# Ring relays for pairs of gather groups in a graph network kernel with attention

## The chip, the cores and the metric

The program runs on one core of a Trainium2 chip. The metric is the device time of one execution in microseconds; lower is better. TensorE is called PE here, VectorE DVE, ScalarE ACT, GpSimd POOL and SyncE SP, as in the profile.

## The reference, cut to what matters

There are 6250 nodes with 256 features, and 106250 edges sorted by their target (100000 random ones and a loop for each node). Three relational convolutions are followed by one attention layer; a layer norm with relu stands ahead of each of the two parts.

```
for l in range(3):                                   # W_rel: 3 x 8 x 256 x 256
    xr  = einsum('nd,rde->rne', x, W_rel[l])
    agg = segment_sum(xr[edge_type, src], dst, 6250)
    x   = relu(agg + x @ W_root[l] + bias[l])

h  = x @ Wv + bv ; q = h @ wq + bq ; k = h @ wk + bk
c  = leaky_relu(q[src] + k[dst], 0.2)
ex = exp(c - segment_max(c, dst)[dst])
out = segment_sum(h[src] * (ex / segment_sum(ex, dst)[dst])[:, None], dst)
```

## The kernel before, in words

The 6250 nodes are 49 tiles of 128. A table in HBM holds for each node and type its transformed row (1 KB); the attention uses a table `h_table` with 260 columns. Loops are handled apart, and the other 100000 edges lie in order of their targets in 792 **chunks** of 128. Tile i of targets begins at chunk s_i and reads the 18 chunks s_i to s_i + 17. The reference's draw gives s_0 to s_48 = 0, 16, 31, 47, 63, 79 and so on to 774: from tile to tile 14 to 17 chunks, 16.16 on the average, so two neighbours share one or two chunks.

There are four passes over all 792 chunks, one for each convolution (l = 0, 1, 2) and one for the attention. In a pass POOL issues 792 indirect DMAs ("gathers", line 590), each of which brings the 128 rows of one chunk into a slot of a **ring** of 40 slots in SBUF. Four gathers are a **group**; the ring holds ten groups, so group n goes where group n - 10 was.

SP carries the ring's accounts in `relay` (line 714). For each group in order it waits until the group's 16 x 4 DMA counts are there (`landed`, line 718) and increments `in_order` (719). Then it looks at the group eight back (`LAG`): from the table `need` it takes how many **pieces** must have been added before that group is free, waits for `added` (729) and increments `released` (730). POOL waits for `released` ahead of the first gather of each group from the eleventh on (588). SP does all that in one line of program: while it waits for a group to come free, it passes on no landing.

A tile's 18 chunks are five pieces: chunks 0 to 3, 4 to 7, 8 to 11, 12 to 15, and 16 with 17. For each piece the planned number of groups (`plan`, piece ends computed at 450 to 452 and 961) is the value of `in_order` that the piece waits for.

- In the convolutions PE adds the pieces of a tile (`sum_tile`, 1617): pieces 0 and 1 of tile i, then in passes 0 and 1 the table of tile i - 1 (`next_table`, 1637), then pieces 2 to 4, then `turn_sum`. Each piece increments `added`.
- In the attention, PE's `attend(i)` (1749) works on two tiles in one loop over pieces c: it turns the weights of tile i (1700), adds piece c - 1 of tile i (1744), and turns the scores of piece c of tile i + 1 (1694). DVE has to put the gathered `q` of tile i + 1 into the masks before (`lower_piece`, 1169, which waits for `in_order`), ACT and DVE make the leaky score (1426, 1114), DVE the largest of each piece (1190) and of the tile (1204, 1206, `neg_max`). The exponentials of a tile (1459, ACT) begin when its `neg_max` is there, for the whole tile at once; then weights are turned on PE, copied by ACT (1465), and the piece is added, which frees slots of the ring.

Of the kernel before, what the change touches and what calls it, by code (L numbers as in the profile page):

```python
# [19 lines left out]
def gnn_program(nc, x, src, dst, etype, w_rel, w_root, bias, wv, bv, wq, bq, wk, bk, out):  # L20
    N, D = x.shape
    E = src.shape[0]
    L, R = w_rel.shape[0], w_rel.shape[1]
    K = D // P
    NT = (N + P - 1) // P
# [24 lines left out]
    GROUP = 4  # L50
    CH = -(-NCH // (2 * GROUP)) * 2 * GROUP
    GROUPS = CH // GROUP
    RINGS = 10
    RING = GROUP * RINGS
    MEAN = -(-(E - N) * P // N)
    SLOTS = -(-(MEAN + P) // P) + 1
    HELD = SLOTS + 1
    PIECES = -(-HELD // GROUP)
    LAG = 8
    AT_ONCE = 7  # L60
    RELEASES = GROUPS - RINGS
    HALF = GROUPS // 2
    STEP = min(SLOTS, (CH - SLOTS) // NT)
    FARB = -(-RUN // HELD)
# [3 lines left out]
    BATCH = 16  # L68
    PARTED = 1
    assert SLOTS <= CH and HELD + 2 * GROUP <= RING and HALF <= P and NCH == CH <= COLS and 0 < FAR_PAD  # L70
    assert PIECES == -(-SLOTS // GROUP)
    assert (SLOTS + GROUP - 2) // GROUP + 1 <= LAG < RINGS and PIECES >= 3
    assert 1 < KM and FIRST_BLOCKS * P <= 512
    PAD_DST = 1e6
    RINGS_PAST = CH // RING
# [7 lines left out]
    def uses(g):  # L83
        return -(-(GROUPS - g) // RINGS)
# [13 lines left out]
    with ctx:  # L98
# [3 lines left out]
        def sem(name):  # L102
            return ctx.enter_context(nc.semaphore(name))

        def sems(name, n):
            return [sem(f"{name}{k}") for k in range(n)]
# [75 lines left out]
        def slot(s, width=HROW):  # L182
            return ring[:, s * HROW:s * HROW + width]
# [3 lines left out]
        def room(rows, cols, dt=F32):  # L187
            part = ring[0:rows, at[0]:at[0] + cols]
            at[0] += cols
            return part if dt == F32 else part.bitcast(dt)  # L190
# [14 lines left out]
        piece_end = room(1, PIECES)  # L205
        piece_ends, piece_ends_i = (room(1, NT * PIECES, of).rearrange("p (t c) -> p t c", c=PIECES) for of in (F32, I32))
# [12 lines left out]
        CREDIT = 1  # L219
# [45 lines left out]
        landed = sems("landed", RINGS)  # L265
        in_order = sem("in_order")
        added = sem("added")
        released = sem("released")
# [34 lines left out]
        def settle(eng, *values):  # L303
            for value in values:
                if not isinstance(value, int):
                    eng.lower_val(value)
            eng.wait_ge(consts_ready, CONSTS)
# [17 lines left out]
        def pieces_done(l, tile):  # L325

            return CREDIT + (l * NT + tile + 1) * PIECES
# [11 lines left out]
        AT_MOST_PIECES = (1 << (NT * PIECES).bit_length()) - 1  # L339
# [32 lines left out]
        plan_rows = plan[:, :].rearrange("p (t s) -> p t s", s=PLAN)  # L372
# [35 lines left out]
        def _(pool):  # L408
# [9 lines left out]
            def step(instruction):  # L418
                steps[0] += 1
                instruction.then_inc(prep_step, 1)  # L420
                pool.wait_ge(prep_step, steps[0])
# [25 lines left out]
                           allow_small_or_imprecise_dtypes=True))  # L447
            step(pool.iota(slot_number, [[1, SLOTS]], base=0, channel_multiplier=0,
                           allow_small_or_imprecise_dtypes=True))
            step(pool.iota(piece_end, [[GROUP, PIECES]], base=2 * GROUP - 1, channel_multiplier=0,  # L450
                           allow_small_or_imprecise_dtypes=True))
            step(pool.memset(piece_end[:, PIECES - 1:PIECES], float(SLOTS - 1 + GROUP)))
            step(pool.iota(limit, [[GROUP, 2]], base=GROUP - 1, channel_multiplier=2 * GROUP,
                           allow_small_or_imprecise_dtypes=True))
            step(pool.iota(five, [[PIECES, NT]], base=0, channel_multiplier=0, allow_small_or_imprecise_dtypes=True))
# [23 lines left out]
            m, row = KEPT // P, KEPT % P  # L479
# [102 lines left out]

            def gather_pass(l, table, width):
                if l:
                    pool.wait_ge(in_order, l * GROUPS)
                for n in range(GROUPS):
                    if n >= RINGS:
                        pool.wait_ge(released, l * RELEASES + n - RINGS + 1)
                    for c in range(GROUP * n, GROUP * (n + 1)):
                        pool.indirect_dma_start(  # L590
                            slot(c % RING, width), None, table,
                            bass.IndirectOffsetOnAxis(ap=code[:, c:c + 1], axis=0)).then_inc(landed[n % RINGS], 16)
# [44 lines left out]
        def _(sp):  # L637
# [76 lines left out]
            def relay(l):  # L714

                counts = []
                for n in range(GROUPS):
                    sp.wait_ge(landed[n % RINGS], 16 * GROUP * (l * uses(n % RINGS) + n // RINGS + 1))
                    sp.sem_inc(in_order, 1)
                    m = n - LAG  # L720
                    if 0 <= m < RELEASES:
                        if m % BATCH == 0:
                            end = min(m + BATCH, GROUPS)
                            _, counts = nc.values_load_multi_w_load_instructions(
                                need[0:1, m:end], engines=[sp.engine], min_val=1, max_val=NT * PIECES,
                                skip_runtime_bounds_check_because="counts of pieces, largest over the tiles")
                        value = (counts[m % BATCH] & AT_MOST_PIECES) + (CREDIT + l * NT * PIECES)
                        settle(sp, value)
                        sp.wait_ge(added, value)
                        sp.sem_inc(released, 1)  # L730
# [18 lines left out]
        def _(dve):  # L749
# [208 lines left out]

            def plan_sums():
                dve.wait_ge(plan_marked, 3)  # L960
                nc.vector.tensor_scalar(plan_rows[:, :, SLOTS:SLOTS + PIECES], piece_ends_i, GROUP.bit_length() - 1, None,
                                        ALU.arith_shift_right).then_inc(plan_reduced, 1)
                nc.vector.tensor_reduce(rounds, passed, AX.X, ALU.add).then_inc(plan_reduced, 1)
                nc.vector.tensor_reduce(need_f, need_sum, AX.X, ALU.max).then_inc(need_reduced, 1)
# [99 lines left out]
            def sum_and_normalise(i, j, b, last=False):  # L1064
                settle(dve, pieces_done(L - 1, i))
                dve.wait_ge(added, pieces_done(L - 1, i))
                nc.vector.tensor_tensor(summed[:, :], sum_ps[b][:, 0:D], root[:, i, :], ALU.add  # L1067
                                        ).then_inc(summed_ready, 1)
                dve.wait_ge(summed_ready, i + 1)
                dve.wait_ge(x_loaded[b], 16 * (j + 1))  # L1070
                nc.vector.scalar_tensor_tensor(root[:, i, :], summed[:, :], 0.0, x_tile[:, b, :], ALU.max, ALU.add
                                               ).then_inc(residual_ready, 1)
                settle(dve, i + 1)
                dve.wait_ge(residual_ready, i + 1)
                statistics(root[:, i, :], NT + i)
                normalise(root[:, i, :], L * USES[b] + j, b)
                if last:
                    dve.wait_ge(in_order, L * GROUPS)
                    nc.vector.tensor_scalar(code[:, :], code[:, :], R.bit_length() - 1, None, ALU.arith_shift_right
                                            ).then_inc(code_shifted, 1)  # L1080

# [87 lines left out]
            def lower_piece(where, j, b, c):  # L1169

                slots, groups = where
                settle(dve, L * GROUPS + groups[c])
                dve.wait_ge(others_ready[b], PIECES * j + c + 1)
                dve.wait_ge(in_order, L * GROUPS + groups[c])
                if c == PIECES - 1:
                    dve.wait_ge(own_loaded[b], 16 * (j + 1))
                for s in slots_of(c):
                    source = ring[:, bass.ds(slots[s] + D, 1)] if s < SLOTS else own_rows[:, b, D:D + 1]
                    last = nc.vector.tensor_scalar(masks[:, b, s, :], masks[:, b, s, :], -FAR, source, ALU.mult, ALU.add)
                last.then_inc(masked[b], 1)  # L1180
# [342 lines left out]
        def _(pe):  # L1523
# [93 lines left out]
            def sum_tile(l, where, j, b, pieces=range(PIECES)):  # L1617
                slots, groups = where
                use = l * USES[b] + j
                if l == 0 and pieces[0] == 0:  # L1620
                    pe.wait_ge(features_loaded[b], 16 * (use + 1))
                    for k in range(K):
                        nc.tensor.matmul(sum_ps[b][:, 0:D], first_T[:, b, k, :], first_root[:, k, :],  # L1623
                                         start=(k == 0), stop=False)
                for c in pieces:
                    settle(pe, l * GROUPS + groups[c])
                    pe.wait_ge(mask_ready[b], PIECES * use + c + 1)
                    pe.wait_ge(in_order, l * GROUPS + groups[c])
                    for s in gathered(c):
                        last = nc.tensor.matmul(sum_ps[b][:, 0:D], masks[:, b, s, :], at_offset(slots[s]),  # L1630
                                                start=(s == 0 and l > 0), stop=(s == SLOTS - 1))
                    last.then_inc(added, 1)
# [158 lines left out]
```

## Time and profile before

| | us |
|---|---|
| median of 3 runs | 4443.56 (4443.05 to 4451.2) |
| span of the profiled execution | 5279.0 |
| busy: PE, POOL, ACT, DVE | 3562.7, 3082.0, 2197.4, 1645.5 |
| first gathers of the four passes begin | 370.5, 1594.0, 2781.7, 3950.0 |
| last gather begins | 5241.2 |

The profiled execution is one with the profiler on; its span is 19% over the median of the runs. Busy time is the union of an engine's instructions; "idle before" is put down to what ended it, "remote" where the semaphore came but nothing that could have sent it ended just then, "issue" where the trace shows no wait.

### The profile page before, as it was taken

The page shows a single profiled execution, that of the slowest core. Times are in us where ns is not written, and L with a number is a line of the kernel's source. Part 1 is how long each engine was busy: PE and PEld are TensorE (multiplying, and loading weights), DVE is VectorE, ACT ScalarE, POOL GpSimd, SP SyncE. Part 2 cuts the span into 40 slices and gives each one's busy share as a digit, 9 for nine tenths or more (in the row PEclk, how much of TensorE's full clock was granted, in tenths as well). Part 3 has the DMA queues.
Part 4 walks back from the last instruction along what each step waited for, and adds up shares of the span by engine and source line. Part 5 has one row for each costly group of instructions (what it writes and reads, how often), then busy time and mean ns, then how long its engine had stood idle before and what let it go on. Part 6 is the DMA issues. An engine that isn't in the chain of part 4 may idle for free.

```text
span 5279.0 us, 56334 instructions
## 1 busy us (share of the span) xinstructions
PE 3562.7 (67%) x12674; PEld 2487.8 (47%) x12674; DVE 1645.5 (31%) x4423; ACT 2197.4 (42%) x6033; POOL 3082.0 (58%) x3322
## 2 busy tenths in 40 slices
PE   9986878787784777777784545555545566666656
PEld 4444555455552545444553334433434455555445
DVE  4533333333431212212121111111113444454444
ACT  2332334344333444334433333333334555565555
POOL 1145666666646666666646666666645555566554
PEclk9997888888896888888896777777776777887778
DMA  6554555555544444444433333333323333333332
GB/s 210 196 195 131 190 173 191 176 187 183 188 156 126 138 132 138 132 138 130 140 125 104 102 102 106 103 103 104 103 81 87 88 91 86 95 103 97 87 88 76
DMA packets 241011, 684.11 MB, mean 130 GB/s; under 512 B 60504, under 2 KB 112308, under 8 KB 215988
## 3 DMA queue, kind: packets, MB, share of 16 engines
q0 software_dynamic: 153360, 421.67, 27.9%
q10 hardware_dynamic: 57240, 186.43, 9.5%
q1 hardware_dynamic: 30092, 72.34, 3.8%
q8 instruction: 128, 2.10, 0.2%
q14 instruction: 191, 1.56, 0.1%
HBM read 504.62 MB, written 175.58 MB: 129 GB/s over the span
## 4 chain that ended last, share of the span: by engine, by line
PE 36%; another core or an unknown queue 29%; ACT 14%; issue 13%; DVE 6%; ACTq 1%; DVEq 0%; DMA 0%; SPq 0%
PE bank L1544 15%; PE sum_ps L1630 11%; ACT masks L1449 5%; PE sum_ps L1744 4%; ACT masks L1355 4%; PE bank L1700 2%; DVE root L806 2%; PE bank L1694 2%; ACT wide L1426 2%; ACT masks L1363 1%; PE turn_ps L1529 1%; PE sum_ps L1623 1%; ACT stage L1465 1%; ACT stage L1262 1%
## 5 line engine op out<-in xcount | busy, mean ns | idle before, releaser
L590 POOL DMA_INDIRECT ring<-table,code x2376 | 2258.3, 950 | 1324.9 <-issue 725.7
L1630 PE MATMUL sum_ps<-ring,masks 128*128 x5292 | 1404.4, 423 | 220.3 <-issue 208.5
L1630 PEld LDWEIGHTS sum_ps<-ring,masks 128*128 128x128 f32 x5292 | 1124.9, 215 | 473.6 <-issue 292.5
L1544 PE MATMUL bank<-wide,xT 128*128 128x512 f32 (+1 forms) x2744 | 1124.1, 564 | 1.4 <-ACT xT L1253 1.4
L590 POOL DMA_INDIRECT ring<-h_table,code x792 | 751.4, 949 | 576.7 <-SPq L730 326.5
L1355 ACT ACTIVATE masks<-node_row,local 128x128 f32<-128x128 f32 x2646 | 788.0, 388 | 24.8 <-issue 10.8
L1544 PEld LDWEIGHTS bank<-wide,xT 128*128 128x128 f32 x2744 | 515.1, 190 | 556.3 <-issue 544.9
L1744 PE MATMUL sum_ps<-ring,stage 128*128 x1764 | 525.5, 448 | 323.4 <-ACT stage L1465 163.1
L1253 ACT ACTIVATE xT<-turn_ps 128x256 f32<-128x256 f32 x196 | 75.6, 386 | 1461.2 <-remote 710.5
L1744 PEld LDWEIGHTS sum_ps<-ring,stage 128*128 128x128 f32 x1764 | 381.4, 229 | 391.2 <-issue 337.6
L1262 ACT COPY stage<-bank 128x512 f32<-128x512 f32 x441 | 242.5, 585 | 647.1 <-remote 436.2
L1671 PE MATMUL bank<-wide,xT 128*128 128x256 f32 x196 | 96.9, 646 | 500.8 <-ACT xT L1253 459.4
L806 DVE SCALAR_TENSOR_TENSOR root<-bank,loops,root 128x256 f32<-128x256 f32 x686 | 330.9, 482 | 221.8 <-ACT stage L1262 102.3
L806 DVE SCALAR_TENSOR_TENSOR root<-bank,loops,bias_row 128x256 f32<-128x256 f32 x98 | 47.4, 484 | 1095.3 <-ACT stage L1262 731.8
L1529 PE MATMUL turn_ps<-ident,z 128*128 128x128 f32 x392 | 97.1, 337 | 427.0 <-DVE z L1039 258.8
L1363 ACT ACTIVATE masks<-masks 128x512 f32<-128x512 f32 (+1 forms) x735 | 364.8, 572 | 0.9 <-remote 0.6
L1426 ACT ACTIVATE wide<-bank,low_key 128x512 f32<-128x512 f32 (+1 forms) x245 | 163.4, 667 | 452.6 <-remote 224.1
L1114 DVE SCALAR_TENSOR_TENSOR wide<-bank,key,wide 128x512 f32<-128x512 f32 (+1 forms) x245 | 176.8, 722 | 554.8 <-ACT wide L1426 335.3
L1067 DVE TENSOR_TENSOR stage<-sum_ps,root 128x256 f32<-128x256 f32 x49 | 20.8, 425 | 929.4 <-remote 897.0
L1671 PEld LDWEIGHTS bank<-wide,xT 128*128 128x128 f32 x196 | 55.0, 310 | 521.5 <-ACT xT L1253 471.1
L1529 PEld LDWEIGHTS turn_ps<-ident,z 128*128 128x128 f32 x392 | 52.3, 162 | 514.3 <-DVE z L1039 297.5
L1449 ACT ACTIVATE masks<-node_row,local 128x128 f32<-128x128 f32 x931 | 281.9, 393 | 0.0
(218 smaller groups left out, 2497.4 us busy)
## 6 DMA issues: line engine op xcount, KB each, us to landing
table<-stage ACTq DMA_DIRECT2D x96, 1024.0 KB
back<-table ACTq DMA_DIRECT2D x49, 1024.0 KB
table<-stage SPq DMA_DIRECT2D x48, 1024.0 KB
ring<-table,code POOLq DMA_INDIRECT x2376
ring<-h_table,code POOLq DMA_INDIRECT x792
h_table<-stage ACTq DMA_DIRECT2D x49, 130.0 KB
back<-h_table ACTq DMA_DIRECT2D x49, 130.0 KB
features<-xT SPq DMA_DIRECT2D x49, 128.0 KB, 4.0
```

The costliest lines, as they stand in the source:

```text
L590: pool.indirect_dma_start(slot(c % RING, width), None, table, bass.IndirectOffsetOnAxis(ap=code[:, c:c + 1], axis=0)).then_inc(landed[n % ...
L806: nc.vector.scalar_tensor_tensor(root[:, i, :], bank[t // 2][:, t % 2 * D:(t % 2 + 1) * D], loop_weight(i, t), root[:, i, :] if t else bia ...
L1114: return nc.vector.scalar_tensor_tensor(part, score_ps[c % 2][:, 0:part.shape[1]], key[:, bass.ds(i, 1)], part, ALU.add, ALU.max)
L1262: nc.scalar.copy(stage[:, b, 512 * q:512 * (q + 1)], bank[q][:, :]).then_inc(evacuated[q], 1)
L1355: instruction = nc.scalar.activation(masks[:, b, s, :], node_row[:, :], ACT.Abs, scale=-1.0, bias=local[:, bass.ds(i, 1), s])
L1363: nc.scalar.activation(part, part, ACT.Relu, scale=-1.0, bias=1.0).then_inc(mask_ready[b], 1)
L1426: return nc.scalar.activation(part, score_ps[c % 2][:, 0:part.shape[1]], ACT.Identity, scale=SLOPE, bias=low_key[:, bass.ds(i, 1)])
L1449: last = nc.scalar.activation(masks[:, b, s, :], node_row[:, :], ACT.Abs, scale=-1.0, bias=local[:, bass.ds(i, 1), s])
L1529: last = nc.tensor.transpose(turn_ps[:, k, :], z[:, b, k * P:(k + 1) * P], ident[:, :])
L1544: last = nc.tensor.matmul(bank[q][:, 0:width], xT[:, b, k, :], weights[:, k, 512 * q:512 * q + width], start=(k == 0), stop=(k == K - 1))
L1630: last = nc.tensor.matmul(sum_ps[b][:, 0:D], masks[:, b, s, :], at_offset(slots[s]), start=(s == 0 and l > 0), stop=(s == SLOTS - 1))
L1744: last = nc.tensor.matmul(sum_ps[b][:, 0:D], attn_slot(s), at_offset(where[0][s]) if s < SLOTS else own_rows[:, b, 0:D], start=(s == 0), s ...
```

## The change

SP's unit becomes a pair of groups, eight gathers. It waits for both groups to land, increments `in_order` once, and releases a pair at a time, the third pair back (`LAG = 3` pairs, six groups). POOL waits for `released` ahead of every second group. The planned values of `in_order` are divided by eight in place of four. Gathers, sums and their order on POOL, PE, DVE and ACT stay.

```diff
-    LAG = 8
+    RELAYED = 2
+    RELAY = RELAYED * GROUP
+    RELAYS = GROUPS // RELAYED
+    LAG = 3
     AT_ONCE = 7
-    RELEASES = GROUPS - RINGS
+    RELEASES = (GROUPS - RINGS) // RELAYED
...
-            step(pool.iota(piece_end, [[GROUP, PIECES]], base=2 * GROUP - 1, channel_multiplier=0,
+            step(pool.iota(piece_end, [[GROUP, PIECES]], base=GROUP - 1 + RELAY, channel_multiplier=0,
...
                 for n in range(GROUPS):
-                    if n >= RINGS:
-                        pool.wait_ge(released, l * RELEASES + n - RINGS + 1)
+                    if n >= RINGS and n % RELAYED == 0:
+                        pool.wait_ge(released, l * RELEASES + (n - RINGS) // RELAYED + 1)
                     for c in range(GROUP * n, GROUP * (n + 1)):
...
-                for n in range(GROUPS):
-                    sp.wait_ge(landed[n % RINGS], 16 * GROUP * (l * uses(n % RINGS) + n // RINGS + 1))
+                for k in range(RELAYS):
+                    for n in range(RELAYED * k, RELAYED * (k + 1)):
+                        sp.wait_ge(landed[n % RINGS], 16 * GROUP * (l * uses(n % RINGS) + n // RINGS + 1))
                     sp.sem_inc(in_order, 1)
-                    m = n - LAG
-                    if 0 <= m < RELEASES:
+                    m = RELAYED * (k - LAG)
+                    if 0 <= m < RELAYED * RELEASES:
...
-                        value = (counts[m % BATCH] & AT_MOST_PIECES) + (CREDIT + l * NT * PIECES)
+                        value = (counts[m % BATCH + RELAYED - 1] & AT_MOST_PIECES) + (CREDIT + l * NT * PIECES)
                         settle(sp, value)
                         sp.wait_ge(added, value)
                         sp.sem_inc(released, 1)
...
-                    settle(pe, l * GROUPS + groups[c])
+                    settle(pe, l * RELAYS + groups[c])
                     pe.wait_ge(mask_ready[b], PIECES * use + c + 1)
-                    pe.wait_ge(in_order, l * GROUPS + groups[c])
+                    pe.wait_ge(in_order, l * RELAYS + groups[c])
```

On SP, in the middle of the first pass, a relay before is one wait for one group's landing (`landed7`), for `added` of an earlier group, and the next value:

```order
L306 REGISTER_ALU [waits consts_ready,added,landed7]
L306 REGISTER_ALU
L724 TENSOR_LOAD need [waits consts_ready,added,landed8]
L306 REGISTER_ALU x2
L306 REGISTER_ALU [waits consts_ready,added,landed9]
```

With the change the same place waits for two groups each time (line numbers are three or four higher):

```order
L309 REGISTER_ALU [waits consts_ready,added,landed0,landed1]
L309 REGISTER_ALU
L728 TENSOR_LOAD need [waits consts_ready,added,landed2,landed3]
L309 REGISTER_ALU x2
L309 REGISTER_ALU [waits consts_ready,added,landed4,landed5]
```

SP's steps are half as many. On POOL, at the beginning of the attention's pass, the 40 gathers of an empty ring go out, then each four wait for one `released`:

```order
L590 DMA ring<-h_table,code 128x260 [waits in_order]
L590 DMA ring<-h_table,code 128x260 x39
L590 DMA ring<-h_table,code 128x260 [waits released]
L590 DMA ring<-h_table,code 128x260 x3
L590 DMA ring<-h_table,code 128x260 [waits released]
```

With the change each eight do:

```order
L593 DMA ring<-h_table,code 128x260 [waits in_order]
L593 DMA ring<-h_table,code 128x260 x39
L593 DMA ring<-h_table,code 128x260 [waits released]
L593 DMA ring<-h_table,code 128x260 x7
L593 DMA ring<-h_table,code 128x260 [waits released]
```

Every second wait of POOL is gone, and the ones that are left ask for eight slots at once.

## Rows read from the trace of the kernel before

**Rows 1.** The page's head and part 1: busy us, share, instructions.
```profile
span 5279.0 us, 56334 instructions
...
PE 3562.7 (67%) x12674; PEld 2487.8 (47%) x12674; DVE 1645.5 (31%) x4423; ACT 2197.4 (42%) x6033; POOL 3082.0 (58%) x3322
```

**Rows 2.** Line 590, the gathers: ns min/median/max, first and last start in us.
```profile
L590 POOL DMA_INDIRECT ring<-table,code x2376: 941/949/1199, 370.5 to 3913.1; - x198
L590 POOL DMA_INDIRECT ring<-h_table,code x792: 941/949/1058, 3950.0 to 5241.2; - x198
```

**Rows 3.** Windows between the passes, POOL: us, busy, PEclk, DMA share, GB/s.
```profile
1543.20:1594.00 50.80, 0.00 (x0) 0.94 0.24 90
...
sum 128.90, POOL 0.00; mean POOL 0.00
```

**Rows 4.** Waits of the whole trace: us in total, times, longest.
```profile
DVE stage L1067 <- remote: 897.0, 44, 74.7
POOL ring L590 <- SPq L730: 842.4, 298, 23.2
```

**Rows 5.** Timeline of POOL: the last gather of a group, the first of the next.
```profile
4119.56 0.94 POOL L590 DMA_INDIRECT ring<-h_table,code  x1 [0.30 <-issue]
4120.81 0.95 POOL L590 DMA_INDIRECT ring<-h_table,code  x1 [0.30 <-issue]
```

**Rows 6.** Line 719, SP's `in_order`, from 4119 to 4124: starts.
```profile
L719 SPq EVENT_SEMAPHORE  x1: 17/17/17, 4122.4 to 4122.4; - x1
```

**Rows 7.** Line 1206, once a tile: tiles 2 to 11, 21 to 29, 47 and 48.
```profile
L1206 DVE TENSOR_SCALAR neg_max<-top,far_max x10: 214/214/215, 4051.1 to 4303.8; 128x1 f32<-128x1 f32 x10
...
L1206 DVE TENSOR_SCALAR neg_max<-top,far_max x9: 212/214/215, 4572.3 to 4762.6; 128x1 f32<-128x1 f32 x9
...
L1206 DVE TENSOR_SCALAR neg_max<-top,far_max x2: 214/214/214, 5241.3 to 5259.9; 128x1 f32<-128x1 f32 x2
```

**Rows 8.** Waits of ACT from 4051 to 4304.
```profile
ACT wide L1426 <- remote: 56.6, 18, 6.1
...
ACT stage L1465 <- remote: 19.5, 9, 3.5
```

**Rows 9.** Waits of ACT from 4572 to 4763.
```profile
ACT stage L1465 <- remote: 22.2, 11, 2.8
...
ACT wide L1426 <- remote: 18.5, 8, 4.0
```

**Rows 10.** Timeline, tile 47's first and third piece: start, us, then the instruction.
```profile
5241.26 0.21 DVE L1206 TENSOR_SCALAR neg_max<-top,far_max 128x1 f32<-128x1 f32 x1
...
5241.56 0.72 ACT L1459 ACTIVATE wide<-wide,neg_max 128x512 f32<-128x512 f32 x1 [0.68 <-issue]
...
5243.69 0.56 ACT L1465 COPY stage<-bank 128x512 f32<-128x512 f32 x1
...
5246.36 2.85 PE L1744 MATMUL sum_ps<-ring,stage 128*128 x8
...
5252.53 1.89 PE L1744 MATMUL sum_ps<-ring,stage 128*128 x8
```

**Rows 11.** Timeline: tile 4's `neg_max`, and POOL let go by its first piece.
```profile
4107.24 0.21 DVE L1206 TENSOR_SCALAR neg_max<-top,far_max 128x1 f32<-128x1 f32 x1
...
4115.80 0.95 POOL L590 DMA_INDIRECT ring<-h_table,code  x1 [6.28 <-SPq L730]
```

**Rows 12.** Timeline: tile 48's last piece, from the masks to `neg_max`.
```profile
5252.70 0.48 DVE L1179 TENSOR_SCALAR masks<-masks,ring 128x128 f32<-128x128 f32 x2 [0.30 <-issue]
...
5253.10 0.28 DVE L1179 TENSOR_SCALAR masks<-masks,back 128x128 f32<-128x128 f32 x1
...
5256.75 0.49 PE L1694 MATMUL bank<-ident,masks 128*128 128x128 f32 x3
...
5257.34 0.58 ACT L1426 ACTIVATE wide<-bank,low_key 128x384 f32<-128x384 f32 x1 [1.33 <-PE bank L1694]
...
5259.92 0.21 DVE L1206 TENSOR_SCALAR neg_max<-top,far_max 128x1 f32<-128x1 f32 x1
```

More of the change, by code:

```diff
@@ L71, in gnn_program @@
     assert PIECES == -(-SLOTS // GROUP)
-    assert (SLOTS + GROUP - 2) // GROUP + 1 <= LAG < RINGS and PIECES >= 3
+    assert GROUPS % RELAYED == RINGS % RELAYED == 0 and (SLOTS + GROUP - 1 + RELAY - 1) // RELAY <= LAG < RINGS // RELAYED and PIECES >= 3
     assert 1 < KM and FIRST_BLOCKS * P <= 512
@@ L449, in _ @@
                            allow_small_or_imprecise_dtypes=True))
-            step(pool.iota(piece_end, [[GROUP, PIECES]], base=2 * GROUP - 1, channel_multiplier=0,
+            step(pool.iota(piece_end, [[GROUP, PIECES]], base=GROUP - 1 + RELAY, channel_multiplier=0,
                            allow_small_or_imprecise_dtypes=True))
-            step(pool.memset(piece_end[:, PIECES - 1:PIECES], float(SLOTS - 1 + GROUP)))
+            step(pool.memset(piece_end[:, PIECES - 1:PIECES], float(SLOTS - 1 + RELAY)))
             step(pool.iota(limit, [[GROUP, 2]], base=GROUP - 1, channel_multiplier=2 * GROUP,
@@ L584, in gather_pass @@
                 if l:
-                    pool.wait_ge(in_order, l * GROUPS)
+                    pool.wait_ge(in_order, l * RELAYS)
                 for n in range(GROUPS):
-                    if n >= RINGS:
-                        pool.wait_ge(released, l * RELEASES + n - RINGS + 1)
+                    if n >= RINGS and n % RELAYED == 0:
+                        pool.wait_ge(released, l * RELEASES + (n - RINGS) // RELAYED + 1)
                     for c in range(GROUP * n, GROUP * (n + 1)):
@@ L960, in plan_sums @@
                 dve.wait_ge(plan_marked, 3)
-                nc.vector.tensor_scalar(plan_rows[:, :, SLOTS:SLOTS + PIECES], piece_ends_i, GROUP.bit_length() - 1, None,
+                nc.vector.tensor_scalar(plan_rows[:, :, SLOTS:SLOTS + PIECES], piece_ends_i, RELAY.bit_length() - 1, None,
                                         ALU.arith_shift_right).then_inc(plan_reduced, 1)
@@ L1077, in sum_and_normalise @@
                 if last:
-                    dve.wait_ge(in_order, L * GROUPS)
+                    dve.wait_ge(in_order, L * RELAYS)
                     nc.vector.tensor_scalar(code[:, :], code[:, :], R.bit_length() - 1, None, ALU.arith_shift_right
@@ L1171, in lower_piece @@
                 slots, groups = where
-                settle(dve, L * GROUPS + groups[c])
+                settle(dve, L * RELAYS + groups[c])
                 dve.wait_ge(others_ready[b], PIECES * j + c + 1)
-                dve.wait_ge(in_order, L * GROUPS + groups[c])
+                dve.wait_ge(in_order, L * RELAYS + groups[c])
                 if c == PIECES - 1:
```

## The prediction, made before the changed kernel was run

> **What bounds the kernel now.** I read the page's first part, then the gathers by their line, the windows between the passes, the waits, and last the timeline of single attention tiles.
>
> POOL is busy 3082.0 us of a span of 5279.0 [rows 1], nearly all of it in 3168 gathers of 949 ns [rows 2]. Between two gathers lie 0.30 us more, so one takes 1.25 us; the reader should see that the first gather of a group, which waits for `released`, comes after the same 0.30 us as the others [rows 5]. From this comes a sum that says more than the shares: the first gather begins at 370.5 [rows 2], 3168 x 1.25 = 3960, POOL stands for 128.9 us between the passes [rows 3], and 5279.0 - 5241.2 - 1.25 = 36.6 follow the last gather [rows 1, 2]. That is 4496 us. The runs have 4443.56, less than this chain. So in the runs POOL has practically no idle time inside a pass and gathers a little faster (from 4443.56 - 536 = 3907 us over 3168: 1.233 us). At 16.16 chunks a tile is given out every 19.9 us (20.2 by the profile); I use 20.0.
>
> The profiled execution is 835 us longer, and its waits show by what: POOL stood 842.4 us for `released` [rows 4], because PE's semaphores came late; DVE's line 1067 alone stood 897.0 us for one that nothing in the trace had just sent ("remote") [rows 4]. In the attention a tile takes 252.7 / 9 = 28.1 us in one stretch and 190.3 / 8 = 23.8 in another [rows 7]. ACT's remote idle time in them is (56.6 + 19.5) / 9 = 8.5 and (22.2 + 18.5) / 8 = 5.1 us a tile [rows 8, 9]; without it both are near 19, and the last step, in which this idle time is absent, takes 18.6 [rows 7]. So I take it that in the runs an attention tile would need about 19 us, and POOL's pace of 20.0 decides, in all four passes.
>
> **The change part by part.** *Steps taken away.* 396 increments and waits for landings, and 376 for `released`, fall away on SP, and half of POOL's waits. POOL's gap ahead of a waiting gather is the same 0.30 us [rows 5], so a wait that is met costs POOL nothing. SP's steps lie beside POOL's 5 us for each group. Value 0; bounds: 0, and a gain of 0.3 us at each of 198 group ends in four passes if they were on the path, which the row excludes for POOL.
>
> The Trainium skill ("TensorE: Matmul & The Clock Gate", "The cost: per-tile semaphore tail") has a rule that speaks for the change: increments serialize, about 26 ns each, and a single one at the end is enough. An estimate by that page's figure: 772 increments x 26 ns = 20 us, a time of 4423. It is stated for increments by matmuls; the trace bears it out only if SP's line of increments ends a wait, and the equal gaps say that it does not where POOL keeps up.
>
> *Landings seen in pairs.* A group's landing reaches `in_order` 4122.4 - 4120.50 = 1.9 us after its last gather [rows 5, 6]. With pairs the first group of a pair is passed on one group, 5.0 us, later. In the convolutions a tile then ends up to 5.0 us later than its data, but every tile does, and POOL still sets the pace: the ring's ten groups are more than the six that a tile touches and the two in flight. The 5.0 us come back only at the end of a pass, where PE still has a tile and its table to do before the next pass can gather [rows 3]. Tile 47 ends in chunk 777, the first group of its pair, so it ends 5.0 us late in the first two passes; in the third there is no table behind it. I take 2 x 5 = 10 us; bounds 0 (PE makes it good) and 3 x 5 = 15.
>
> *Slots freed in pairs.* This is the term that counts. Before, group n waits for group n - 10 alone. Now the pair k waits for both groups of pair k - 5, and it takes eight gathers until its first chunk may be used. In the convolutions one tile is in the ring at a time and nothing closes. In the attention two are: `attend(i)` frees tile i's slots while tile i + 1's scores, up to chunk s_i+1 + 17, must be complete for its `neg_max`. If that chunk lies in the pair that takes the place of the pair with chunk s_i, a ring closes: tile i's `neg_max`, its first piece added, the slots free, eight gathers, landing, the last piece of tile i + 1 scored, its `neg_max`. Chunks 33 or 34 on from s_i are in the fifth pair after it only if s_i is 7 in a pair (or 6 with a step of 17). Counted over the reference's draw this holds for 15 of the 48 steps (to tiles 3 to 11, 40, 41, 43, 44, 46, 47). With single groups the tenth group would have to be reached, and 3 + 34 = 37 is less than 40: it holds for none, so the path isn't in the trace of before, but all its parts are.
>
> From `neg_max` to POOL's restart it is 4115.80 - 4107.45 = 8.35 us in a tile where POOL stood for just this [rows 11]. In the tile without remote idle time: exponential, turn, copy, and the first piece's sum ends at 5246.36 + 2.85 = 5249.21, 7.7 after 5241.47 [rows 10], with 0.3 for SP and POOL 8.0. I take 8.2. Eight gathers take 7 x 1.25 + 0.95 = 9.7 [rows 2, 5], landing and `in_order` 1.9 [rows 5, 6]. From the last piece's landing to `neg_max` there are the masks, 5253.38 - 5252.70 = 0.7, and from the score's turn to `neg_max` 5260.13 - 5256.75 = 3.4 [rows 12], with 0.2 for two waits 4.3.
>
> Sum 8.2 + 9.7 + 1.9 + 4.3 = 24.1 us against 20.0: 4.1 us x 15 = 62 us. Bounds: if the attention's tiles took 23.8 in the runs too, as in the quicker stretch [rows 7], 0.3 x 15 = 4 us; with the shortest tile, 18.6, 5.5 x 15 = 83. I take 62 because the sum of the runs leaves no room for 23.8. POOL can't make it good afterwards, since its own pace is the bound.
>
> *The shorter lag.* SP now holds back a landing until pair k - 4 is free (before: group n - 9). So the last piece of tile i + 1 is shown only after piece 1 or 2 of tile i is added. In the tile without remote idle time the third piece's sum ends at 5252.53 + 1.89 = 5254.42, 13.0 us after `neg_max` [rows 10]; with 0.4 for SP and the 4.3 this ring takes 17.7, less than 20. Value 0; if each of 47 tiles were 1 us over, 47 us.
>
> Sum: 62 + 10 = 72 us. On the profiled execution that is 5279 to about 5351; on the median 4443.56 to 4516.
>
> **The rivals.**
> First, the attention is not paced by POOL in the runs. If its tiles take 22 to 23.8 us there and the other passes less, the closed ring adds 4 to 32 us, with the 10 some 28: about 4472. For it: the spacing in the trace [rows 7]. Against: the remote idle time inside it [rows 8, 9].
>
> Second, the lag binds as well. DVE's `lower_piece` stands in line before leaky scores of earlier pieces, so a landing held back stops these too. At 1 to 2 us in each of 47 tiles beside the 72: 4563 to 4610. For it: SP stands in one line for landings and sums, and POOL's 842.4 us were waits for SP [rows 4]; against it the 17.7 us above.
>
> Third, and on the other side, it becomes faster. Pair k may be gathered once pair k - 2 has landed; before, group n needed group n - 2. If landings are slow, POOL can now run on where it stood, and SP does half the steps. It decides only if POOL stands in the runs for a landing. Price: at the most the 0.3 us of SP and POOL at the 298 places where POOL stood [rows 4], 89 us, at a quarter of them 22: 4421. Against: the sum of 4496 leaves no such places.
>
> Fourth, no change. The ring closes, but the scores of the last piece come late enough in `attend` anyway: 4444 to 4452.
>
> **How the numbers follow.** The forecast has 0.62, with its own range of 4485 to 4550 (bounds of the 4.1 us, 2.9 to 5.5, and of the 10); the first rival 0.13, the second 0.10, the third 0.07, the fourth 0.08. A difference under 0.2%, some 9 us, can't be told from none here. So slower 0.62 + 0.13 + 0.10 = 0.85, same 0.08, faster 0.07. The range leaves out the third and fourth rivals and the upper half of the second: 4460 to 4575.
>
> **What the profile of the changed kernel would show.** 396 `in_order` and 376 `released` on SP; gathers of 0.95 us with 0.30 between them as before. The lengths of the first three passes unchanged within 10 us. In the attention, a wait of POOL for `released` in the middle of each tile from 3 to 11, longer than the 6.28 us of before [rows 11], with eight gathers behind it, then the last piece's masks 2 us after the eighth; the spacing of `neg_max` up by about 4 us there, and not in tiles 12 to 39. Wrong would be: the spacing up everywhere (the second rival), or the convolution passes longer by tens of us, or the fifteen steps unchanged. If remote idle time falls in other places, the profiled spacing is worth less than the runs.

## The result and the profile after

The change made the kernel slower: 4534.81 us (median of 4 runs, 4531.57 to 4540.1) against 4445.94 for the kernel before beside it, a ratio of 1.0198 with a 95% interval of 1.0183 to 1.0212, or 88.9 us more.

The page's head of the changed kernel answers to [rows 1]; the last line is the chain of work that ended last, by engine:

```profile
span 4538.4 us, 54810 instructions
...
PE 3525.2 (78%) x12674; PEld 2444.0 (54%) x12674; DVE 1639.6 (36%) x4423; ACT 2187.7 (48%) x6033; POOL 3076.8 (68%) x3322
...
POOL 59%; issue 21%; PE 13%; DVE 3%; DMA 2%; ACT 1%; ACTq 0%; SPq 0%; DVEq 0%; POOLq 0%
```

No engine is busy for longer than before; 1524 instructions are gone. This span can't be set against the 5279.0 of [rows 1], an execution 19% over the runs, with hundreds of microseconds of waits that the trace puts down to nobody [rows 4]. So the kernel before was profiled a second time (first experiment below), and that profile stands beside the changed one here.

The gathers by their line, in the changed kernel: one still takes 0.95 us with 0.30 between two, as in [rows 2, 5], but POOL stands 94.9 us for `released` (line 734), in 33 places.

```profile
L593 POOL DMA_INDIRECT ring<-table,code x2376: 942/946/1192, 372.9 to 3400.6; - x198
L593 POOL DMA_INDIRECT ring<-h_table,code x792: 940/946/1062, 3424.5 to 4501.0; - x198
its engine sat idle before it (us, times) until:
  issue: 1003.1, 3133
  SPq L734: 94.9, 33
```

The same view of the kernel before, from its second profile:

```profile
L590 POOL DMA_INDIRECT ring<-table,code x2376: 940/946/1206, 370.4 to 3394.9; - x198
L590 POOL DMA_INDIRECT ring<-h_table,code x792: 942/946/1067, 3414.3 to 4409.5; - x198
its engine sat idle before it (us, times) until:
  issue: 999.5, 3146
...
  SPq L730: 13.7, 20
```

The reader should subtract: the attention's pass lasts 4501.0 - 3424.5 = 1076.5 us in place of 4409.5 - 3414.3 = 995.2, 81 us more, while the three convolutions with the gaps between them last 3027.7 in place of 3024.5. The time was lost in the attention.

Where in it, the lines of `neg_max` tell, once a tile as in [rows 7]: in the changed kernel tiles 2 to 11, then 12 to 39.

```profile
L1210 DVE TENSOR_SCALAR neg_max<-top,far_max x10: 214/214/215, 3501.6 to 3728.6; 128x1 f32<-128x1 f32 x10
...
L1210 DVE TENSOR_SCALAR neg_max<-top,far_max x28: 213/214/216, 3749.1 to 4307.5; 128x1 f32<-128x1 f32 x28
```

and before, tiles 2 to 11 and 12 to 38:

```profile
L1206 DVE TENSOR_SCALAR neg_max<-top,far_max x10: 211/214/215, 3486.8 to 3669.6; 128x1 f32<-128x1 f32 x10
...
L1206 DVE TENSOR_SCALAR neg_max<-top,far_max x27: 214/214/215, 3690.1 to 4222.6; 128x1 f32<-128x1 f32 x27
```

The nine steps to tiles 3 to 11 take 227.0 / 9 = 25.2 us in place of 182.8 / 9 = 20.3; from tile 12 on it is 558.4 / 27 = 20.7 against 532.5 / 26 = 20.5. Over all 48 steps, the fifteen that the prediction named take 24.5 to 26.1 us each, 379.1 in place of 306.0 together (+73.1); the other 33 take 2.9 more in sum.

In the nine steps POOL (its gathers from 3501.5 to 3728.7) stands for `released` nine times, 5.5 us each; the nine steps lost 44.2 us:

```profile
  SPq L734: 49.6, 9
  issue: 41.4, 136
```

One ring can be followed with the finger, from tile 5's `neg_max` to tile 6's, in the timeline of the changed kernel (start, length, engine, and in brackets the idle time ahead and its releaser):

```profile
3577.72 0.21 DVE L1210 TENSOR_SCALAR neg_max<-top,far_max 128x1 f32<-128x1 f32 x1
...
3582.38 3.00 PE L1748 MATMUL sum_ps<-ring,stage 128*128 x8
...
3585.68 0.94 POOL L593 DMA_INDIRECT ring<-h_table,code  x1 [5.21 <-SPq L734]
...
3594.42 0.94 POOL L593 DMA_INDIRECT ring<-h_table,code  x1 [0.30 <-issue]
...
3597.56 0.48 DVE L1183 TENSOR_SCALAR masks<-masks,ring 128x128 f32<-128x128 f32 x2 [7.74 <-SPq L723]
3597.96 0.28 DVE L1183 TENSOR_SCALAR masks<-masks,back 128x128 f32<-128x128 f32 x1
3598.15 0.75 DVE L1118 SCALAR_TENSOR_TENSOR wide<-bank,key,wide 128x512 f32<-128x512 f32 x1
...
3599.04 0.87 PE L1698 MATMUL bank<-ident,masks 128*128 128x128 f32 x3 [5.96 <-DVE wide L1118]
...
3602.60 0.21 DVE L1210 TENSOR_SCALAR neg_max<-top,far_max 128x1 f32<-128x1 f32 x1
```

`neg_max` ends at 3577.93; the first piece's sum ends at 3585.38; SP frees the pair and POOL restarts at 3585.68 (7.75 us). The eighth gather from there starts at 3594.42 and ends at 3595.36 (9.68). The last piece's masks wait for `in_order` until 3597.56 (2.20); PE turns the scores at 3599.04, and the next `neg_max` ends at 3602.81 (5.25). The sum is 24.88 us.

Between the passes (windows on POOL from the start of a pass's last gather to the next pass's first; the mark x1 or x2 is that last gather), the changed kernel and then the kernel before in its second profile, as in [rows 3]:

```profile
1363.30:1390.70 27.40, 0.95 (x1) 0.98 0.24 87
2379.30:2406.90 27.60, 0.99 (x2) 0.99 0.24 86
3400.60:3424.50 23.90, 0.99 (x2) 0.71 0.13 30
sum 78.90, POOL 2.93; mean POOL 0.98
```

```profile
1364.45:1388.80 24.35, 0.94 (x1) 0.99 0.27 98
2379.35:2401.75 22.40, 0.94 (x1) 1.00 0.32 106
3394.90:3414.30 19.40, 0.96 (x2) 0.76 0.16 26
sum 66.15, POOL 2.84; mean POOL 0.95
```

The gaps are 12.75 us longer together, and each of the three grew.

The account of the two profiles, 4538.4 - 4446.0 = 92.4: the fifteen steps +73.1, the other steps +2.9, the gaps +12.7, and +4.8 ahead of the attention's first `neg_max` (it comes 37.0 us after the pass's first gather, 32.2 before). The rest, -1.1, is the start (+2.5), the convolutions (-5.0) and the tail (+1.3).

### The profile page after: what moved, and what is told of

Read it like the earlier page. It is cut to its first block, busy times and chain, and to the rows that moved or that the text cites. A ratio compares the mean times of both kernels' runs of the same rounds, so it can differ in the third digit from the quotient of the medians.

```text
span 4538.4 us, 54810 instructions
## 1 busy us (share of the span) xinstructions
PE 3525.2 (78%) x12674; PEld 2444.0 (54%) x12674; DVE 1639.6 (36%) x4423; ACT 2187.7 (48%) x6033; POOL 3076.8 (68%) x3322
## 3 DMA queue, kind: packets, MB, share of 16 engines
q0 software_dynamic: 153360, 421.67, 32.2%
## 4 chain that ended last, share of the span: by engine, by line
POOL 59%; issue 21%; PE 13%; DVE 3%; DMA 2%; ACT 1%; ACTq 0%; SPq 0%; DVEq 0%; POOLq 0%
POOL ring L593 59%; PE bank L1548 7%; PE sum_ps L1748 3%; DMA ring<-h_table,code 2%; PE bank L1704 1%; DVE wide L1118 1%; PE bank L1698 1%; DVE chunk_max L1194 1%; PE sum_ps L1634 1%; ACT masks L1453 0%; PE turn_ps L1533 0%; DMA ring<-table,code 0%; DMA table<-stage 0%; ACT wide L1463 0%; DVE masks L1183 0%
## 5 line engine op out<-in xcount | busy, mean ns | idle before, releaser
L1634 PE MATMUL sum_ps<-ring,masks 128*128 x5292 | 1430.5, 429 | 572.1 <-SPq L723 554.3
L1548 PEld LDWEIGHTS bank<-wide,xT 128*128 128x128 f32 x2744 | 520.6, 192 | 562.8 <-issue 550.2
L1359 ACT ACTIVATE masks<-node_row,local 128x128 f32<-128x128 f32 x2646 | 788.0, 387 | 25.1 <-issue 11.1
L1748 PE MATMUL sum_ps<-ring,stage 128*128 x1764 | 501.5, 433 | 8.9 <-ACT stage L1469 8.9
L1183 DVE TENSOR_SCALAR masks<-masks,ring 128x128 f32<-128x128 f32 x882 | 195.1, 306 | 495.1 <-SPq L723 430.0
L1698 PE MATMUL bank<-ident,masks 128*128 128x128 f32 x931 | 173.4, 315 | 202.3 <-DVE wide L1118 135.6
L1071 DVE TENSOR_TENSOR stage<-sum_ps,root 128x256 f32<-128x256 f32 x49 | 20.8, 425 | 784.5 <-PE sum_ps L1634 784.5
L1704 PE MATMUL bank<-ident,wide 128*128 128x128 f32 x931 | 176.4, 320 | 121.0 <-ACT wide L1463 121.0
L1698 PEld LDWEIGHTS bank<-ident,masks 128*128 128x128 f32 x931 | 127.8, 163 | 258.2 <-issue 244.9
L1704 PEld LDWEIGHTS bank<-ident,wide 128*128 128x128 f32 x931 | 132.8, 167 | 144.1 <-issue 143.7
```

Source lines behind the costliest of these rows:

```text
L1359: instruction = nc.scalar.activation(masks[:, b, s, :], node_row[:, :], ACT.Abs, scale=-1.0, bias=local[:, bass.ds(i, 1), s])
L1548: last = nc.tensor.matmul(bank[q][:, 0:width], xT[:, b, k, :], weights[:, k, 512 * q:512 * q + width], start=(k == 0), stop=(k == K - 1))
L1698: last = nc.tensor.transpose(score_ps[c % 2][:, s % GROUP * P:(s % GROUP + 1) * P], masks[:, b, s, :], ident[:, :])
L1704: last = nc.tensor.transpose(attn_ps[c % 2][:, s % GROUP * P:(s % GROUP + 1) * P], scores[b][:, s * P:(s + 1) * P], ident[:, :])
L1748: last = nc.tensor.matmul(sum_ps[b][:, 0:D], attn_slot(s), at_offset(where[0][s]) if s < SLOTS else own_rows[:, b, 0:D], start=(s == 0), s ...
```

## The experiments

**The kernel before, a second profile.** No edit.

> The kernel before once more, unchanged, for a profile in which PE's semaphores don't come late. Theory (POOL paces all four passes): span 4440 to 4452 us, each pass from the first to the last gather within 10 us of 791 x 1.252 = 990 us, all steps of the attention 19 to 21 us but for those of 17 chunks, and no waits of tens of us put down to remote. First rival of the prediction (the attention is not paced by POOL): its pass takes 1050 us or more here too.

Measured: span 4446.0 us. The passes last 994.1, 990.6, 993.1 and 995.2 us, the steps 19.1 to 20.7 but for one of 22.2 (to tile 4, which is not one of 17 chunks). In the waits of the whole trace, the line that stood 897.0 us for "remote" in [rows 4] now stands for PE's sums, and POOL's 842.4 us are 13.7:

```profile
DVE stage L1067 <- PE sum_ps L1630: 780.6, 49, 30.0
...
POOL ring L590 <- SPq L730: 13.7, 20, 1.5
```

The first rival's tiles of 22 to 23.8 us are not there, and its pass of 1050 us or more is not either. But its premise, that POOL does not pace the attention, holds in a small measure. The gathers go out at their own pace (in the attention POOL stands 4.1 us for `released`), which is 774 / 48 = 16.1 chunks of 1.25 us, or 20.2 us a tile. `neg_max` comes every 20.5 us, and so falls behind its data. For tile 2 it begins 8.1 us after the last gather of the group that it needs, for tile 48 17.0 us after the pass's last gather (4409.5):

```profile
POOL ring L590 <- SPq L730: 4.1, 6, 0.9
...
3478.66 0.95 POOL L590 DMA_INDIRECT ring<-h_table,code  x1 [0.30 <-issue]
...
3486.78 0.21 DVE L1206 TENSOR_SCALAR neg_max<-top,far_max 128x1 f32<-128x1 f32 x1
...
L1206 DVE TENSOR_SCALAR neg_max<-top,far_max x49: 211/214/215, 3446.5 to 4426.5; 128x1 f32<-128x1 f32 x49
```

The chain of work that ended last says the same. From the attention's first gather to the end of the program, POOL's gathers are 12.1% of it in the kernel before and 38.8% in the changed kernel, where the closed rings bring them in:

```profile
by line: PE sum_ps L1744 21.7%; issue 18.8%; ACT masks L1449 12.6%; POOL ring L590 12.1%; PE bank L1694 8.8%; PE bank L1700 7.8%; ACT wide L1426 5.0%; DVE chunk_max L1190 3.1%; DVE wide L1114 2.8%; ACT stage L1465 1.9%; ACT wide L1459 1.5%;
```

```profile
by line: POOL ring L593 38.8%; issue 22.1%; PE sum_ps L1748 10.7%; DMA ring<-h_table,code 6.1%; PE bank L1704 4.8%; DVE wide L1118 3.8%; PE bank L1698 3.4%; DVE chunk_max L1194 2.9%; ACT masks L1453 1.5%; ACT wide L1463 1.0%; DVE masks L118
```

Between two `neg_max` late in the pass (tiles 30 and 31, 20.51 us apart) that chain runs through PE, ACT and DVE alone. So before the change the attention's tiles follow the data for the first few tiles, and after that the tile's own work.

**Freeing by pairs alone.**

```diff
-                for n in range(GROUPS):
-                    sp.wait_ge(landed[n % RINGS], ...)
-                    sp.sem_inc(in_order, 1)
+                for k in range(RELAYS):
+                    for n in range(RELAYED * k, RELAYED * (k + 1)):
+                        sp.wait_ge(landed[n % RINGS], ...)
+                        sp.sem_inc(in_order, 1)
+                    m = RELAYED * (k - LAG)     # one wait for added, one released, for the pair
```

> Half of the change alone: slots are freed by pairs of groups (376 increments of released, third pair back) as in the changed kernel, but in_order is still incremented for each group of four. Theory (a ring of waits closes in 15 steps of the attention, 25.3 us long in the changed kernel's trace against the 20.4 of its other steps): the chunk that the next tile's neg_max waits for lies in the first group of its pair in all 15 steps, so it is now seen after four gathers and not after eight, 5.0 us earlier; the ring takes 25.3 - 5.0 = 20.3 us, no more than POOL's own pace. The 15 steps lose their 73 us and the ends of the passes theirs: 4440 to 4456 us, spacing of neg_max 20 to 21 in all steps. Rival A (freeing by pairs costs by itself, since POOL stands for two groups): 60 us or more stay, 4505 or more. Rival B (the held-back landing of the shorter lag costs): as A, but spread over all tiles.

Measured: 4442.08 us against 4446.56 for the kernel before beside it, ratio 0.9989 (0.998 to 0.9998). Tiles 2 to 11 are back at 185.2 / 9 = 20.6 us a step, and the gaps sum up to 64.5:

```profile
L1210 DVE TENSOR_SCALAR neg_max<-top,far_max x10: 213/214/215, 3479.5 to 3664.7; 128x1 f32<-128x1 f32 x10
```

The fifteen steps take 310.3 us together (306.0 before, 379.1 in the changed kernel), and both rivals fall: freeing two groups at once costs nothing here as long as the landing of the first four gathers is told by itself. One thing was not as expected: not all steps took 20 to 21 us; they range from 19.0 to 21.8, and the step to tile 18 took 23.0.

**Landings by pairs alone.**

```diff
+                for k in range(RELAYS):
+                    for n in range(RELAYED * k, RELAYED * (k + 1)):
+                        sp.wait_ge(landed[n % RINGS], ...)
                     sp.sem_inc(in_order, 1)
+                    for m in range(RELAYED * (k - LAG), RELAYED * (k - LAG + 1)):
                         ...                     # wait for added, released, for each group
```

> The other half alone: in_order is incremented once for each pair of groups as in the changed kernel, but slots are freed group by group (752 increments of released, sixth and fifth group back), and POOL waits for each group. Theory: in the 15 steps the first piece of a tile frees the second group of a pair, four gathers fill it, and the pair is seen: 25.3 - 5.0 = 20.3 us, no more than POOL's pace, so their 73 us fall away. What stays is the part outside the 15 steps (89 - 73 = 16 us, by the prediction 10 of it where a pass ends): 4455 to 4465 us. Rival A (landings seen late carry most of the loss): 4505 or more. Rival B (the ring needs both halves and the pass ends cost nothing): 4440 to 4450.

Measured: 4462.08 us against 4446.56, ratio 1.0035 (1.0021 to 1.0049), 15.5 us more. The fifteen steps are short again (312.4 us), the gaps long:

```profile
L1211 DVE TENSOR_SCALAR neg_max<-top,far_max x10: 214/214/215, 3498.1 to 3684.5; 128x1 f32<-128x1 f32 x10
```

```profile
1360.80:1387.95 27.15, 0.94 (x1) 0.98 0.26 88
2376.80:2404.20 27.40, 0.95 (x2) 1.00 0.24 87
3397.10:3420.90 23.80, 0.92 (x1) 0.72 0.13 30
sum 78.35, POOL 2.82; mean POOL 0.94
```

186.4 / 9 = 20.7 us a step; the gaps are those of the changed kernel to 0.6 us, and the first `neg_max` comes 37.1 us into the pass, as there. So neither half alone lengthens the fifteen steps: it takes both, eight gathers between a slot's freeing and a landing's telling. What the landings by pairs cost by themselves is the gaps and the first tile of the attention, 12.2 + 4.9 = 17 us of the profile; its whole span is 14.3 us longer.

**The pairs moved by one group.**

```diff
-                    for n in range(RELAYED * k, RELAYED * (k + 1)):
+                    for n in range(max(RELAYED * k - 1, 0), min(RELAYED * k + 1, GROUPS)):
...
-                    if n >= RINGS and n % RELAYED == 0:
+                    if n >= RINGS - 1 and n % RELAYED == 1:
```

> The changed kernel with its pairs moved by one group: group 0 alone, then groups 1 and 2, 3 and 4 and so on, group 197 alone (100 units a pass in place of 99); landings and releases by these pairs, third pair back. Theory: which steps the ring closes in depends only on where the tiles begin against the pairs. Now it is the steps to tiles 27, 28, 29 and 30, and none of the 15 from before. 4 x 4.9 = 20 us and the 16 outside the steps: about 4480 us (4462 to 4492), and the spacing of neg_max is about 25 us in the steps to tiles 27 to 30 and 20 to 21 in those to tiles 3 to 11. Rival (a coarser unit costs the same wherever its borders lie): 4525 to 4545, with the 15 steps as long as before or all steps longer.

Measured: 4476.72 us against 4446.56, ratio 1.0069 (1.0056 to 1.0083). Tiles 2 to 11, then 26 to 30, and POOL's idle time in the latter:

```profile
L1210 DVE TENSOR_SCALAR neg_max<-top,far_max x10: 214/214/215, 3488.8 to 3673.6; 128x1 f32<-128x1 f32 x10
...
L1210 DVE TENSOR_SCALAR neg_max<-top,far_max x5: 214/214/214, 3980.8 to 4081.2; 128x1 f32<-128x1 f32 x5
```

```profile
  issue: 19.5, 64
  SPq L734: 17.1, 4
```

184.8 / 9 = 20.5 us in the old place, 100.4 / 4 = 25.1 in the new one, with four waits of POOL. The same unit, moved by four chunks against the tiles, costs 30 us in place of 89. This run decides most: what differs is the place of the borders, and that the first and the last unit of a pass hold one group.

**The changed kernel with a ring of 12 groups.**

```diff
-    RINGS = 10
+    RINGS = 12
...
-        plan = sb("plan", [1, NT * PLAN], I32)
-        need = sb("need", [1, GROUPS], I32)
+        book = sb("book", [33, NT * PLAN], I32)
+        plan, need = book[0:1, :], book[32:33, 0:GROUPS]
```

> The changed kernel with a ring of 12 groups (48 slots) in place of ten; the lag stays at three pairs, and a small table is moved to another partition to make room. Theory: the wanted pair would have to be the sixth after the one that the first piece frees; chunks 33 or 34 on from a tile's first chunk never lie in it, so the ring of waits closes in no step. The 73 us fall away, the 16 outside stay: 4455 to 4465 us, all steps 20 to 21 us. Rival (seeing landings and freeing slots in coarser units costs by itself): 4505 or more.

Measured: 4460.72 us against 4446.56, ratio 1.0034 (1.0022 to 1.0047). The attention's pass lasts 994.6 us, all steps but the last are 19.9 to 20.7, and the first `neg_max` still comes 37.0 us into the pass. One more pair of groups opens the ring; what the landings by pairs cost stays. (In the edit one copy also counts on another's semaphore.)

**The kernel before with a ring of 12 groups** (the same edit, as a control).

> The kernel before with a ring of 12 groups in place of ten (the same small table moved as in the other kernel with 12). A control: with single groups the ring of waits closes in no step with ten groups either, so two groups more bring little: theory 4432 to 4450 us. Rival (slots are scarce in the attention anyway, and the kernel with pairs and 12 groups won for that reason): 4425 or less, by over 20 us.

Measured: 4441.08 us against 4444.8, ratio 0.9993 (0.9983 to 1.0002), no change that can be told. Slots are not scarce with single groups, so the 12 groups with pairs did not win by mere room: they opened the ring.

**Freeing by pairs, landings singly, 12 groups** (the second experiment with the same edit).

> The kernel that frees slots by pairs and shows landings singly, with a ring of 12 groups. Theory: its attention pass took 1000.7 us from the first to the last gather, that of pairs with a ring of 12 groups 994.6, so about 6 us less than it: 4430 to 4442 us, below the kernel before by 0.1 to 0.3%. Rival (POOL's pace of 1.25 us a gather leaves nothing more): 4440 to 4450.

Measured: 4440.56 us against 4444.8, ratio 0.9988 (0.9979 to 0.9997). Its attention's pass, 991.0 us from the first to the last gather, is shorter than the 1000.7 with ten groups, but the time is the same to 2 us: the last `neg_max` begins at 4420.8, with ten groups at 4420.2. The gathers ended earlier and the tiles did not, as one expects where the tile's own work sets their pace. The ranges of theory and rival overlap, and 4440.56 lies in both; the 6 us of the theory were not gained. No version here beats the kernel before by 0.2%.

**The lag alone.**

```diff
-    LAG = 8
+    LAG = 6
```

> The kernel before with LAG 6 in place of 8, so that SP looks at the group six back, as the changed kernel does with its three pairs, but group by group. Theory: the held-back landing closes a ring of 17.7 us, less than POOL's 20, and costs nothing: 4438 to 4455 us. Rival (the second of the prediction, the shorter lag binds in every tile): 1 to 2 us in each of 47 tiles, 4490 to 4540 us.

Measured: 4438.7 us against 4444.8, ratio 0.9986 (0.9977 to 0.9995). The second rival falls. The kernel may be 6 us faster; its gaps are 63.6 us in place of 66.0 and the first pass 990.7 in place of 994.1, too little to say why.

**More increments on SP.**

```diff
                     sp.sem_inc(in_order, 1)
+                    for _ in range(4):
+                        sp.sem_inc(spare, 1)
```

> The kernel before with four more increments on SP, of a semaphore that nobody waits for, behind each increment of in_order: 3168 more. Theory (SP's increments lie beside POOL's 5 us for each group and on no path): 4438 to 4455 us. By the Trainium skill (TensorE: Matmul & The Clock Gate, section The cost: per-tile semaphore tail) increments serialize at about 26 ns each; an estimate by that page's figure is 3168 x 26 ns = 82 us, 4520 to 4530 us, if SP's line were on the path.

Measured: 4455.21 us against 4451.46, ratio 1.0009 (1.0 to 1.0018): 3.8 us for 3168 increments, 1.2 ns each, and by the interval 0 to 8 us, or 2.5 ns each at the most. The median is just over the expected 4438 to 4455, but the kernel before was slower beside it too (4451.46, where it was 4444.8 and 4446.56 beside the other runs). The 82 us of the estimate are far outside the interval: SP's line of increments is not what the kernel waits for.

## Why the prediction was right, and where its sizes were off

**The bound.** Right for the convolutions: in the second profile each pass lasts 990.6 to 995.2 us for 791 steps from gather to gather, 1.25 to 1.26 us each. For the attention it was only nearly right. The prediction took it that a tile needs about 19 us there and that POOL's 20.0 decides; the tile's own work takes 20.5, a little more than POOL's 20.2, and the difference collects as data that wait in the ring. Steps of that pass take 20.4 on the average (980.0 / 48). The 20.0 was short for POOL as well. It came from taking the 128.9 us between the passes [rows 3] as the runs' own; counted in the same way they are 66.15 - 2.84 = 63.3 in the second profile, so the passes are longer and a gather's step is 1.255 us, not 1.233. "POOL can't make it good afterwards, since its own pace is the bound" came out all the same: the other 33 steps made nothing good, and the tile's own work is no quicker than POOL.

**Steps taken away, 0.** Right. For this step the Trainium skill ("TensorE: Matmul & The Clock Gate", "The cost: per-tile semaphore tail") gave a rule that increments serialize at about 26 ns each; an estimate by that page's figure was a gain of 20 us. The measurement decides: 3168 more increments on SP cost 3.8 us, a twentieth of what that price would make of them. Taking 376 away by freeing in pairs alone went with 4.5 us less, but so did the shorter lag with 6 us less and no increment away; a gain of a few us can't be told from this. The page states the rule for matmuls that each increment when they complete; SP's increments beside POOL's gathers are another case.

**Landings seen in pairs, 10 us.** The mechanism was right, and its place too narrow. The "2 x 5" became three gaps, longer by 3.1, 5.2 and 4.4 us: the third gap, for which the prediction took nothing since no table follows, grew as well, for POOL waits for the last tile's rows of `h_table` (ACT stores them at 3420.96, the first gather starts at 3424.46), and these come out of that tile's sum. And the first tile of the attention was forgotten: its chunk 17 lies in the first group of a pair, so its `neg_max` comes 4.8 us later, and nothing is in the line then that could hide it. Together 17.5 us in the profile; landings by pairs alone cost 15.5 in the runs.

**Slots freed in pairs, 62 us.** The step that counts was right in its place (the fifteen steps, and after the shift the four to tiles 27 to 30), in its cause (eight gathers: with four on either side these steps fall back to 20.7 and 20.8 us) and nearly in size: 73.1 us. Of its terms, 8.2 to POOL's restart was 7.75, the 9.7 of eight gathers 9.68, the 1.9 to the landing seen by DVE 2.20, and the 4.3 from there to `neg_max` 5.25. The last term was mis-sized: on DVE the leaky scores of earlier pieces stand in line behind the masks that wait for the landing (3598.15 in the timeline), and PE's turn waits for them, so it comes 1.5 us after the masks and not 0.7; from the turn to `neg_max` it is 3.8 in place of 3.4. A ring of 25.3 us (the mean of the fifteen steps) against 20.4 is 4.9 a step in place of 24.1 against 20.0 and 4.1. Both sides of the difference were too short, by 1.2 and 0.4 us, and so the errors cancelled in part. That line on DVE was named under the second rival, as a price of the lag; it belonged into this sum.

**The shorter lag, 0.** Right; a shorter lag alone cost nothing.

**What the profile would show.** Waits of POOL in the named steps, eight gathers behind each, the masks about 2 us after the eighth: all there. "Longer than the 6.28 us of before" was wrong: they are 5.5 us; the 6.28 of [rows 11] is from the long first execution.

**Left open.** The steps to tiles 18 and 34, of 17 chunks, took 23.5 and 23.7 us in place of 20.5 and 20.4, and POOL did not stand for `released` in either. In the step to tile 18 DVE stood 8.24 us for `in_order`:

```profile
3864.65 0.87 DVE L1183 TENSOR_SCALAR masks<-masks,ring 128x128 f32<-128x128 f32 x4 [8.24 <-SPq L723]
```

By the draw the last two pieces of tile 18 end in one pair, and the last three of tile 34, so their data are told at once and the work on them comes in one heap behind it. In the second profile of before and with 12 groups these steps are 20.5 and 20.4; there the tiles lag further behind their data. That this is the reason was not tried. Steps around the two were shorter, so that all 33 other steps lost 2.9 us together.

## What to carry to other kernels

Where a ring's slots are freed by the work of one tile while the next tile's data must pass through the same slots, go round the circle once: work to freeing, the transfers of one unit, the telling of the landing, work. Compare that sum with the pace of a tile, whoever sets it; coarser accounts add the transfers of a unit to it, at freeing and at landing, and cost nothing on this circle until the sum passes the pace, and then only in the tiles whose borders fall badly. Apart from the circle, a landing told late costs wherever the next work waits for just that landing: here at the ends of the passes and at the attention's first tile. If units must be coarse, keep one of the two sides fine, move the borders, or add a unit of slots.

## What was not expected of the hardware

The same program took 5279.0 us in one profiled execution and 4446.0 in another, with busy times within 3% of each other on all engines; the difference was idle time. The largest "remote" waits [rows 4] are on a line that in the second profile waits for PE's sums, so it looks as if PE's semaphores came late; why they did is open. PE's mean granted clock was lower as well, 0.813 against 0.890, and the traces don't show which came first. Here the durations of the long execution could be used, and its idle time could not: where a trace has "remote" waits of hundreds of microseconds, take a second one.

In the nine closed steps PE's granted clock was lower, with the same 684 matmuls: the mean of the windows of tiles 2 to 11 is 0.77 in the changed kernel and 0.84 before (of its two levels, 1.0 is 2.4 GHz and 0.5 is 1.2), and PE is busy 151.13 us in place of 140.57. What PE did there is in the timeline: once a step it stands for the last piece's leaky score, 5.96 us in the step shown. Whether the slower clock is part of the 5.25 us at the ring's end was not tried.

```profile
3501.60:3728.60 227.00, 151.13 (x684) 124.24 (x684) 102.11 (x315) 131.12 (x351) 136.31 (x145) 0.77 0.35 96
```

```profile
3486.80:3670.00 183.20, 140.57 (x684) 117.36 (x684) 105.22 (x317) 130.49 (x352) 138.72 (x147) 0.84 0.44 120
```
